# Mamba decays in SBUF two units deep, one scan for two states, a second mixer bank, and state sums on GpSimd

## Chip, cores and metric

One core of a Trainium2 chip runs the kernel. The metric is the device time of one execution in microseconds (us). Five engines work side by side, each through its own queue in order: TensorE (PE), VectorE (DVE), ScalarE (ACT), GpSimd (POOL) and SyncE (SP, which issues most DMAs). They meet only at semaphores.

## What is computed

Eight sequences of 512 tokens with 256 features go through four layers, each followed by a residual sum and a layer norm: a Mamba mixer, a mixture of 16 experts (4 chosen) with a shared expert, a second state-space mixer with 16 states, and a mixture of 8 experts (2 chosen). All arithmetic is fp32. What the change touches is the recurrence of the Mamba mixer, with 512 channels and 16 states for each:

```
def step(h, inp):
    d_t, B_t, C_t, x_t = inp
    dA = jnp.exp(d_t[..., None] * A)
    h = h * dA + d_t[..., None] * B_t[:, None, :] * x_t[..., None]
    y_t = jnp.sum(h * C_t[:, None, :], axis=-1)
    return (h, y_t)
```

In the second mixer the decay is one number for each channel and state (`sigA`), the same at every token, and the 16 states are summed over the channels by a matmul with a column of ones.

## The kernel before

The mixers run one after another in the order m0 m1 m2 m3 m4 s0 m5 m6 s1 s2 m7 s3 s4 s5 s6 s7 (m: Mamba, s: second mixer, with the number of the sequence). A Mamba mixer is 32 **units**: a unit is two states of one block of 128 channels, over 512 tokens. A second mixer is 16 units. Four consecutive Mamba units are the eight states of half a channel block. Between the units lie the pieces of the neighbouring mixers (projections `in`, `xpj`, `dt`, `z`, `out`; norms, routing, dispatch, combining) and the subs `f` of the expert stages. A planner writes one global order, `ORDER`, from fixed costs (`COST`, `SUB_COST`), and each engine walks through that same order and issues its own part of each piece. The order doesn't change here, nor do the costs.

A Mamba unit k before the change:

- ACT (`decays`, L838) writes the two decays exp(delta * A) to the PSUM banks `da0` and `da1`, one state in each. There is one bank for each state, so ACT waits until DVE has multiplied the state that was scanned in that bank (`bank_free`).
- POOL (`scan_input`, L748) multiplies u by the two rows of B into `ub`, 128x1024, a ring of four units. It waits until the unit four earlier has been summed by PE (`reduced`).
- DVE (`scan`) takes for each of the two states a scan of 512 tokens (L1059) that reads the PSUM decays and `ub` and writes back to PSUM, and then a product with the row of C (L1063) that reads PSUM and writes `ub`.
- POOL (`add_pair`, L756) adds the two states of the unit, 128x512, one piece later.
- PE (`sum_states`, L1304) adds four units in the bank `y_ps` by matmuls with the identity, two instructions to a unit, two pieces later.
- DVE (`take_y`, L1072 to L1078) takes the finished bank into `y`.

In a second mixer ACT copies the constant decays to `da0` and `da1` (L842), DVE scans each state into `ub` (L1057), and PE sums them (L1312).

PSUM has eight banks: `da0`, `da1`, `y_ps`, `mix`, `o_ps` and three of `gu_ps` for the experts' first product. All projections, transposes and router products of the mixers go through the one bank `mix`: PE waits in `fill` until the last user of `mix` has been drained (`mix_drained`). On POOL `scan_input(k + 1)` is issued before `add_pair(k - 1)`. POOL also issues the indirect DMAs that scatter rows to the experts (L790) and gather them back (L806).

Of the kernel before, what the change touches and what calls it, by code (L numbers as in the profile page):

```python
# [52 lines left out]
UNIT_RING, GU_RING, DN_RING, XS_RING, YO_RING, H_RING, TX_RING, BANKS = 4, 3, 3, 6, 3, 3, 3, 3  # L53
# [202 lines left out]
PAIRED = {}  # L256
# [33 lines left out]
_pair, _sums = 0, 0  # L290
for _kind, _b in MIXERS:
    for _k in range(UM if _kind == "m" else US):
        number(UNIT, (_kind, _b, _k))
        PAIRED[_kind, _b, _k] = _pair
        if _kind == "m":
            _pair, _sums = _pair + 1, _sums + 1
        else:
            _sums += 2
        RED[_kind, _b, _k] = _sums
# [4 lines left out]
for _p in ORDER:  # L304
# [4 lines left out]
    if _p[0] in ("u", "su"):  # L309
        _kind, _b, _k = ("m" if _p[0] == "u" else "s"), _p[1], _p[2]  # L310
        if _kind == "m" and _k < UM and _k % 4 == 0:
            number(BANK_Y, ("m", _b, _k // 4))
# [79 lines left out]
def state_bank(v, j):  # L392
    return 2 * v + j


def build(nc, d):
    with ExitStack() as ctx:
# [38 lines left out]
        ub = sb("ub", [P, UNIT_RING, 2, L])  # L436
        xp0 = sb("xp0", [P, 2, L])
# [40 lines left out]
        da = [ps(f"da{i}") for i in range(2)]  # L478
        y_ps, mix, o_ps = ps("y_ps"), ps("mix"), ps("o_ps")
# [21 lines left out]
        mix_filled, mix_drained = sem("mix_filled"), sem("mix_drained")  # L501
# [4 lines left out]
        da_done, bx_done, bank_free = sem("da_done"), sem("bx_done"), sem("bank_free")  # L506
        paired, reduced, y_drained = sem("paired"), sem("reduced"), sem("y_drained")
# [39 lines left out]


        def units_scanned(v):
            return 2 * (v + 1)  # L550
# [8 lines left out]
        def _(sp):  # L559
# [14 lines left out]
            def piece(p):  # L574
# [26 lines left out]
                elif name == "rows":  # L601
                    (kind, b), half, what, slot = p[1:]
                    last = ROWS_BEFORE[p]
                    if last:
                        v, by_c = last
                        if by_c:
                            sp.wait_ge(bank_free, units_scanned(v))
# [12 lines left out]
                elif name == "xpj":  # L620
                    b = p[1]
                    sp.wait_ge(mix_drained, MIX[p] + 1)
# [101 lines left out]
        def _(pool):  # L724
            nc.gpsimd.memset(gat[:], 0.0)
            nc.gpsimd.memset(eps_b[:], EPS)
            nc.gpsimd.memset(ones_e[:], 1.0).then_inc(prep_pool, 1)

            def scan_input(kind, b, k):
                v = UNIT[kind, b, k]  # L730
                if v >= UNIT_RING:
                    former = unit_before(v)
                    pool.wait_ge(reduced, RED[former])
# [6 lines left out]
                else:  # L740
# [3 lines left out]
                    if k == 0:  # L744
                        pool.wait_ge(mix_drained, MIX["xp", b, KD - 1] + 1)
# [810 lines left out]
```

## Time and profile before

| | us |
|---|---|
| median of 3 runs | 3686.34 (3684.25 to 3689.5) |
| the profiled execution's own time | 3696.3 |
| its span, first to last instruction | 3694.5 |

| | PE | DVE | ACT | POOL |
|---|---|---|---|---|
| busy us | 2633.4 | 2281.7 | 1261.8 | 1635.5 |
| share of the span | 71% | 62% | 34% | 44% |

The mean granted clock of TensorE is 0.829 of full speed. No engine is busy throughout; the work is a chain that goes from engine to engine in a fixed order. The first Mamba unit is scanned at 72 us, the last near 2595 us; the last second mixer ends near 3415 us, and expert stages and combining fill the rest.

### The profile page before, as it was taken

The numbers are of one execution on the slowest core, as the hardware profiler recorded it, in microseconds if no ns is written. First come the engines' busy times: TensorE is split into PE (matmuls) and PEld (weight loads), VectorE is DVE, ScalarE is ACT, GpSimd is POOL, SyncE is SP. The second block draws the span as 40 slices with busy tenths as digits, with TensorE's granted clock in tenths as the row PEclk, the third lists the DMA queues.
The fourth block names the chain that finished last, engine by engine and source line by source line (L and its number), as shares of the span: only waits on it lengthen the run. The fifth ranks groups of instructions, "written<-read, shape, count | busy, mean of one in ns | idle before, by whom it ended". The sixth has DMA issues, their size and how long they took to land.

```text
span 3694.5 us, 33044 instructions
## 1 busy us (share of the span) xinstructions
PE 2633.4 (71%) x8218; PEld 1428.9 (39%) x8218; DVE 2281.7 (62%) x3764; ACT 1261.8 (34%) x2468; POOL 1635.5 (44%) x1063
## 2 busy tenths in 40 slices
PE   3555675654677657877757688857778869797876
PEld 1124343322445424453424433533435333343544
DVE  4977558774557775686697645677555545545232
ACT  2242243241244332442433234334332434423222
POOL 2755346455345454453465542465443253433010
PEclk6567886866888878898878898879989879988898
DMA  8122552113556324685542354665645566666576
GB/s 281 52 75 82 182 174 69 64 51 125 182 175 196 111 66 149 202 263 171 181 136 98 129 181 141 222 200 187 224 164 177 176 193 212 209 225 228 185 266 221
DMA packets 318043, 611.99 MB, mean 166 GB/s; under 512 B 35360, under 2 KB 163488, under 8 KB 317728
## 3 DMA queue, kind: packets, MB, share of 16 engines
q1 hardware_dynamic: 299424, 559.53, 46.7%
q0 software_dynamic: 18432, 50.36, 4.1%
q8 instruction: 70, 1.15, 0.1%
q14 instruction: 117, 0.96, 0.1%
HBM read 509.08 MB, written 100.66 MB: 165 GB/s over the span
## 4 chain that ended last, share of the span: by engine, by line
PE 33%; DVE 21%; issue 15%; DMA 10%; POOL 9%; ACT 3%; SPq 2%; DVEq 0%; POOLq 0%; ACTq 0%
PE gu_ps L1457 8%; DVE da L1059 7%; PE o_ps L1477 4%; DMA gu_w<-gu_in 4%; POOL ub L748 4%; PE mix L1293 4%; PE y_ps L1312 4%; POOL xs_dram L790 3%; PE gu_ps L1450 3%; DVE ub L1063 2%; PE y_ps L1304 2%; DVE r L1204 2%; DMA ys_dram<-yo 2%; POOL gat L806 2%; PE gu_ps L1426 1%
## 5 line engine op out<-in xcount | busy, mean ns | idle before, releaser
L748 POOL TENSOR_TENSOR ub<-u_buf,b_rows 128x1024 f32<-128x1024 f32 x256 | 605.1, 2364 | 566.0 <-PE y_ps L1304 416.8
L1457 PE MATMUL gu_ps<-gu_w,tx 128*128 128x352 f32 (+1 forms) x1604 | 725.9, 579 | 48.9 <-DMA gu_w<-gu_in 48.1
L1059 DVE TENSOR_TENSOR_SCAN da<-da,ub 128x512 f32<-128x512 f32 x512 | 625.6, 1222 | 134.6 <-ACT da L838 92.4
L1304 PE MATMUL y_ps<-ub,par 128*128 128x512 f32 x512 | 365.0, 814 | 446.8 <-POOL ub L756 237.7
L838 ACT ACTIVATE da<-delta,par 128x512 f32<-128x512 f32 x512 | 345.5, 691 | 467.3 <-DVE ub L1063 466.8
L756 POOL TENSOR_TENSOR ub<-ub 128x512 f32<-128x512 f32 x256 | 326.7, 1276 | 347.3 <-DVE ub L1063 346.9
L1477 PE MATMUL o_ps<-dn_w,tx 88*128 88x256 f32 (+1 forms) x1604 | 440.4, 399 | 51.5 <-issue 49.5
L1026 DVE SCALAR_TENSOR_TENSOR tanh_f<-tanh_f,gu_ps 128x256 f32<-128x256 f32 (+1 forms) x497 | 188.4, 379 | 464.6 <-ACT tanh_f L858 463.5
L865 ACT COPY tx<-gu_ps 128x512 f32<-128x512 f32 (+1 forms) x426 | 218.4, 513 | 591.4 <-PE gu_ps L1434 380.1
L1477 PEld LDWEIGHTS o_ps<-dn_w,tx 88*128 88x128 f32 (+1 forms) x1604 | 317.3, 201 | 236.9 <-issue 183.1
L1457 PEld LDWEIGHTS gu_ps<-gu_w,tx 128*128 128x128 f32 x1604 | 304.1, 211 | 221.0 <-issue 125.0
L1057 DVE TENSOR_TENSOR_SCAN ub<-da,ub 128x512 f32<-128x512 f32 x256 | 297.6, 1205 | 113.8 <-ACT da L842 96.6
L1063 DVE TENSOR_TENSOR ub<-da,c_rows 128x512 f32<-128x512 f32 x512 | 353.6, 691 | 22.2 <-DMA c_rows<-bc_dram 4.7
L1304 PEld LDWEIGHTS y_ps<-ub,par 128*128 128x128 f32 x512 | 110.1, 243 | 608.5 <-POOL ub L756 203.7
L806 POOL DMA_INDIRECT gat<-ys_dram,slots x192 | 184.3, 960 | 324.3 <-DMA ys_dram<-yo 188.9
L1426 PE MATMUL gu_ps<-par,h 128*88 128x128 f32 (+1 forms) x802 | 171.6, 298 | 200.9 <-DVE h L1033 200.9
L858 ACT ACTIVATE tanh_f<-gu_ps 128x256 f32<-128x256 f32 (+1 forms) x497 | 178.1, 359 | 359.8 <-PE gu_ps L1450 222.1
L1312 PE MATMUL y_ps<-ub,par 128*16 128x512 f32 x512 | 266.4, 652 | 18.8 <-DVE ub L1057 18.8
L790 POOL DMA_INDIRECT xs_dram<-xg,slots x192 | 187.1, 975 | 209.1 <-DVE slots L1195 156.6
L1426 PEld LDWEIGHTS gu_ps<-par,h 128*88 128x88 f32 (+1 forms) x802 | 97.4, 140 | 404.8 <-issue 387.5
L851 ACT COPY yo<-o_ps 128x256 f32<-128x256 f32 x302 | 111.9, 371 | 398.0 <-PE o_ps L1477 256.4
L1450 PE MATMUL gu_ps<-xgT,gu_w 128*128 128x256 f32 x768 | 194.7, 404 | 49.2 <-DMA gu_w<-sgu_in 41.2
(137 smaller groups left out, 3133.4 us busy)
## 6 DMA issues: line engine op xcount, KB each, us to landing
dn_w<-dn_in SPq DMA_DIRECT2D x401, 256.0 KB, 3.5
gu_w<-gu_in SPq DMA_DIRECT2D x198, 512.0 KB, 5.1
gu_w<-gu_in SPq DMA_DIRECT2D x203, 352.0 KB, 4.3
xs<-xs_dram SPq DMA_DIRECT2D x302, 128.0 KB, 3.5
ys_dram<-yo SPq DMA_DIRECT2D x302, 128.0 KB, 3.3
b_rows<-bc_dram SPq DMA_DIRECT2D x64, 512.0 KB, 5.5
c_rows<-bc_dram SPq DMA_DIRECT2D x64, 512.0 KB, 5.8
gu_w<-sgu_in SPq DMA_DIRECT2D x48, 512.0 KB, 4.2
```

Source lines behind the costliest of these rows:

```text
L748: nc.gpsimd.tensor_tensor(ub[:, v % UNIT_RING], src.to_broadcast([P, 2, L]), rows[what][:, slot], ALU.mult).then_inc(bx_done, 1)
L756: nc.gpsimd.tensor_tensor(x[:, 0], x[:, 0], x[:, 1], ALU.add).then_inc(paired, 1)
L790: nc.gpsimd.indirect_dma_start(xs_dram[layer][g % 2], bass.IndirectOffsetOnAxis(ap=slots[layer][:, g, at:at + 1], axis=0), xg[:, MIXER_NO[ ...
L838: nc.scalar.activation(da[j][:], delta[:, c], ACT.Exp, scale=neg_a[:, c, s:s + 1]).then_inc(da_done, 1)
L1059: link(nc.vector.tensor_tensor_scan(da[j][:], da[j][:], x, 0.0, ALU.mult, ALU.add))
L1063: nc.vector.tensor_tensor(x, da[j][:], rows["c"][:, slot, j], ALU.mult).then_inc(bank_free, 1)
L1304: nc.tensor.matmul(y_ps[:], ident, ub[:, v % UNIT_RING, 0], start=(k % 4 == 0), stop=(k % 4 == 3)).then_inc(reduced, 1)
L1312: nc.tensor.matmul(y_ps[0:NST, :], onecol[:, NST - 1 - st:2 * NST - 1 - st], ub[:, v % UNIT_RING, j], start=(k == 0 and j == 0), stop=(k = ...
L1426: last = nc.tensor.transpose(bank[0:n, j * P:(j + 1) * P], h[:, no % H_RING, j * n:(j + 1) * n], ident)
L1450: last = nc.tensor.matmul(bank[:, which * D:(which + 1) * D], w[:, lo:lo + P], xgT[:, k, s.n * D:(s.n + 1) * D], start=(k == 0), stop=(k = ...
L1457: last = nc.tensor.matmul(bank[:, 0:n], tx[:, (first - 2) % TX_RING, 1, k], w[:, k * n:(k + 1) * n], start=(k == 0), stop=(k == KD - 1))
L1477: last = nc.tensor.matmul(o_ps[:, 0:D], tx[0:rows_n, (i - 1) % TX_RING, 0, j], w[0:rows_n, j * D:(j + 1) * D], start=(s.first and j == 0), ...
```

## The change

Decays go to an SBUF ring of two units, `da[:, m % 2, j, :]`. The first decay of the second state is zero (a `memset` at the start, and ACT writes from token 1 on), so that one scan over 1024 elements goes through both states; it reads `da` and `ub` in SBUF and writes `ub`. One product of 1024 elements with the rows of C follows. POOL sums: from the second unit of four on it adds the unit to `acc` (128x1024), and after the fourth it adds the halves of `acc` into `y_sum` (128x512). PE no longer takes part in the Mamba sums. `take_y` reads `y_sum` and `y`, both in SBUF. In the second mixers the copies by ACT are gone: the scan reads one decay of SBUF with a step of zero. The freed banks become a second `mix` bank and a fourth of `gu_ps`. The memory that the software DMA queue keeps in SBUF for descriptors is set to 4096 bytes of each partition.

```diff
-UNIT_RING, GU_RING, DN_RING, XS_RING, YO_RING, H_RING, TX_RING, BANKS = 4, 3, 3, 6, 3, 3, 3, 3
+UNIT_RING, GU_RING, DN_RING, XS_RING, YO_RING, H_RING, TX_RING, BANKS = 4, 3, 3, 6, 3, 3, 3, 4
+MIX_BANKS, DA_RING = 2, 2
...
+        def additions(b, k):
+            return 3 * QUAD[b, k] + max(k % 4, 1)
+        def mix_at(p):
+            return mix_ps[MIX[p] % MIX_BANKS]
+        def drained(p):
+            return mix_drained[MIX[p] % MIX_BANKS]
+        def uses(p):
+            return MIX[p] // MIX_BANKS + 1
...
             def scan_input(kind, b, k):
                 v = UNIT[kind, b, k]
                 if v >= UNIT_RING:
                     former = unit_before(v)
-                    pool.wait_ge(reduced, RED[former])
+                    if former[0] == "m":
+                        pool.wait_ge(added, additions(*former[1:]))
+                    else:
+                        pool.wait_ge(reduced, RED[former])
...
-            def add_pair(kind, b, k):
-                v = UNIT[kind, b, k]
-                pool.wait_ge(bank_free, units_scanned(v))
-                x = ub[:, v % UNIT_RING]
-                nc.gpsimd.tensor_tensor(x[:, 0], x[:, 0], x[:, 1], ALU.add).then_inc(paired, 1)
+            def add_unit(b, k):
+                q = QUAD[b, k]
+                pool.wait_ge(unit_done, UNIT["m", b, k] + 1)
+                x = ub[:, UNIT["m", b, k] % UNIT_RING]
+                if k % 4 == 1:
+                    pool.wait_ge(summed, q)
+                    nc.gpsimd.tensor_tensor(acc[:], ub[:, UNIT["m", b, k - 1] % UNIT_RING], x, ALU.add).then_inc(added, 1)
+                elif k % 4:
+                    pool.wait_ge(added, additions(b, k - 1))
+                    nc.gpsimd.tensor_tensor(acc[:], acc[:], x, ALU.add).then_inc(added, 1)
+                if k % 4 == 3:
+                    pool.wait_ge(added, additions(b, k))
+                    pool.wait_ge(y_taken, q)
+                    nc.gpsimd.tensor_tensor(y_sum[:], acc[:, 0], acc[:, 1], ALU.add).then_inc(summed, 1)
...
+            def decays(b, k):
+                m = mamba_unit(b, k)
+                act.wait_ge(delta_done, 2 * MAMBA_NO[b] + 1 + (k // 4 == CB - 1))
+                act.wait_ge(scanned, max(m - DA_RING + 1, 0))
+                c = (k // 4) % 4
                 for j in range(2):
+                    s = 8 * (k // 16) + 2 * (k % 4) + j
+                    nc.scalar.activation(da[:, m % DA_RING, j, j:], delta[:, c, j:], ACT.Exp,
+                                         scale=neg_a[:, c, s:s + 1]).then_inc(da_done, 1)
...
+            def scan(b, k):
+                v, m = UNIT["m", b, k], mamba_unit(b, k)
+                x = ub[:, v % UNIT_RING]
+                dve.wait_ge(da_done, 2 * (m + 1))
+                dve.wait_ge(bx_done, v + 1)
+                nc.vector.tensor_tensor_scan(flat(x), flat(da[:, m % DA_RING]), flat(x), 0.0, ALU.mult,
+                                             ALU.add).then_inc(scanned, 1)
+                dve.wait_ge(scanned, m + 1)
+                half, slot = k // 16, k % 4
+                dve.wait_ge(rows_loaded["c", slot], 16 * ROWS_NO["rows", ("m", b), half, "c", slot])
+                nc.vector.tensor_tensor(x, x, rows["c"][:, slot], ALU.mult).then_inc(unit_done, 1)
+            def scan_ssm(b, k):
+                v = UNIT["s", b, k]
+                dve.wait_ge(bx_done, v + 1)
                 for j in range(2):
+                    x, s = ub[:, v % UNIT_RING, j], 2 * (k // 2) + j
+                    last = nc.vector.tensor_tensor_scan(x, decay[:, k % 2, s:s + 1].to_broadcast([P, L]), x, 0.0,
+                                                        ALU.mult, ALU.add)
+                last.then_inc(unit_done, 1)
...
-                    nc.vector.scalar_tensor_tensor(y[:, c], xc[:, c], d_m[:, c:c + 1], y_ps[:], ALU.mult,
-                                                   ALU.add).then_inc(y_drained, 1)
+                    nc.vector.scalar_tensor_tensor(y[:, c], xc[:, c], d_m[:, c:c + 1], y_sum[:], ALU.mult,
+                                                   ALU.add).then_inc(y_taken, 1)
...
+                    link(nc.vector.tensor_tensor(y[:, c], y[:, c], y_sum[:], ALU.add))
+                    dve.wait_ge(drained(("z", b, c)), uses(("z", b, c)))
+                    nc.vector.tensor_tensor(y[:, c], y[:, c], z_g[:], ALU.mult).then_inc(y_taken, 1)
...
             def fill(p):
-                pe.wait_ge(mix_drained, MIX[p])
+                pe.wait_ge(drained(p), MIX[p] // MIX_BANKS)
...
-                elif name == "u" and 2 <= p[2] < UM + 2:
-                    sum_states("m", p[1], p[2] - 2)
...
-    nc = bacc.Bacc("TRN2", target_bir_lowering=False, num_devices=1)
+    nc = bacc.Bacc("TRN2", target_bir_lowering=False, num_devices=1, dynamic_dma_scratch_size=4096)
```

Where a drain of `mix` also told PE that a result was ready in SBUF, PE now waits for it by name (before `dt`, `rt`, `sdl` and `so`).

## Rows read from the trace of the kernel before

**Rows 1.** The page: busy time, share of the span and instructions of each engine.
```profile
span 3694.5 us, 33044 instructions
PE 2633.4 (71%) x8218; PEld 1428.9 (39%) x8218; DVE 2281.7 (62%) x3764; ACT 1261.8 (34%) x2468; POOL 1635.5 (44%) x1063
```
**Rows 2.** The page: chain that ended last, share of the span by engine.
```profile
PE 33%; DVE 21%; issue 15%; DMA 10%; POOL 9%; ACT 3%; SPq 2%; DVEq 0%; POOLq 0%; ACTq 0%
```
**Rows 3.** Windows, one to a Mamba mixer: length; busy time (instructions) PE, PEld, DVE, ACT, POOL; clock.
```profile
72.00:250.00 178.00, 92.28 (x112) 27.69 (x112) 148.06 (x167) 63.75 (x91) 123.33 (x70) 0.61 0.22 79
250.00:555.00 305.00, 203.76 (x665) 124.73 (x666) 198.17 (x306) 101.98 (x197) 137.17 (x85) 0.80 0.43 133
775.00:1117.00 342.00, 213.22 (x690) 130.09 (x691) 199.94 (x315) 103.73 (x201) 153.05 (x101) 0.76 0.42 136
1505.00:1828.00 323.00, 246.26 (x826) 143.75 (x825) 218.29 (x359) 129.01 (x267) 148.34 (x94) 0.87 0.64 207
2307.00:2606.00 299.00, 218.35 (x732) 125.08 (x730) 209.03 (x347) 112.89 (x238) 164.52 (x110) 0.87 0.65 212
sum 2113.00, PE 1387.40 PEld 790.06 DVE 1513.11 ACT 745.14 POOL 1103.83; mean PE 173.42 PEld 98.76 DVE 189.14 ACT 93.14 POOL 137.98
```
**Rows 4.** Groups by line: busy, mean ns of one, idle before and its releaser.
```profile
L748 POOL TENSOR_TENSOR ub<-u_buf,b_rows 128x1024 f32<-128x1024 f32 x256 | 605.1, 2364 | 566.0 <-PE y_ps L1304 416.8
L1059 DVE TENSOR_TENSOR_SCAN da<-da,ub 128x512 f32<-128x512 f32 x512 | 625.6, 1222 | 134.6 <-ACT da L838 92.4
L1304 PE MATMUL y_ps<-ub,par 128*128 128x512 f32 x512 | 365.0, 814 | 446.8 <-POOL ub L756 237.7
L756 POOL TENSOR_TENSOR ub<-ub 128x512 f32<-128x512 f32 x256 | 326.7, 1276 | 347.3 <-DVE ub L1063 346.9
L1057 DVE TENSOR_TENSOR_SCAN ub<-da,ub 128x512 f32<-128x512 f32 x256 | 297.6, 1205 | 113.8 <-ACT da L842 96.6
L1063 DVE TENSOR_TENSOR ub<-da,c_rows 128x512 f32<-128x512 f32 x512 | 353.6, 691 | 22.2 <-DMA c_rows<-bc_dram 4.7
```
**Rows 5.** Waits over the span: total, times, longest.
```profile
POOL ub L748 <- PE y_ps L1312: 487.9, 58, 42.5
DVE front_t L1009 <- PE mix L1293: 115.8, 28, 14.9
DVE xg L1269 <- PE mix L1413: 76.0, 16, 6.5
DVE xg L1248 <- PE mix L1357: 46.9, 13, 7.9
```
**Rows 6.** Scans of line 1059 in m0's first half and m6's second: duration, first and last start.
```profile
L1059 DVE TENSOR_TENSOR_SCAN da<-da,ub x35: 1220/1220/1232, 72.0 to 137.4; 128x512 f32<-128x512 f32 x35
...
L1059 DVE TENSOR_TENSOR_SCAN da<-da,ub x32: 1211/1220/1232, 1974.0 to 2044.7; 128x512 f32<-128x512 f32 x32
```
**Rows 7.** Lines 1222, 1204, 1165, 1063: minimum, median and maximum ns; first and last start.
```profile
L1222 DVE SCALAR_TENSOR_TENSOR xc<-front_t x32: 680/683/7581, 26.6 to 2257.0; 128x512 f32<-128x512 f32 x32
...
L1204 DVE SCALAR_TENSOR_TENSOR r<-gat,wts,r x192: 458/485/5268, 1171.8 to 3685.5; 128x256 f32<-128x256 f32 x192
...
L1165 DVE TENSOR_TENSOR_SCAN inc<-par,tot x10: 223/358/2125, 307.1 to 3459.8; 128x64 f32<-128x64 f32 x5, 128x128 f32<-128x128 f32 x3, 128x32 f32<-128x32 f32 x2
...
L1063 DVE TENSOR_TENSOR ub<-da,c_rows x512: 690/691/693, 73.3 to 2594.0; 128x512 f32<-128x512 f32 x171
```
**Rows 8.** Timeline near 1436 us, POOL, then DVE: start, duration, instruction.
```profile
1436.63 2.35 POOL L748 TENSOR_TENSOR ub<-xp,c_rows 128x1024 f32<-128x1024 f32 x1
1438.92 2.34 POOL L748 TENSOR_TENSOR ub<-x2T,c_rows 128x1024 f32<-128x1024 f32 x1
1441.22 2.34 POOL L748 TENSOR_TENSOR ub<-xp,c_rows 128x1024 f32<-128x1024 f32 x1
...
1436.54 7.58 DVE L1222 SCALAR_TENSOR_TENSOR xc<-front_t 128x512 f32<-128x512 f32 x1
```
**Rows 9.** Timeline near 185 us: DVE and POOL meet.
```profile
183.94 2.35 POOL L748 TENSOR_TENSOR ub<-u_buf,b_rows 128x1024 f32<-128x1024 f32 x1 [5.87 <-PE y_ps L1304]
...
185.37 1.47 DVE L1222 SCALAR_TENSOR_TENSOR xc<-front_t 128x512 f32<-128x512 f32 x1
...
186.25 1.71 POOL L756 TENSOR_TENSOR ub<-ub 128x512 f32<-128x512 f32 x1
```
**Rows 10.** Timeline near 230 us: 1536 elements on DVE; DMA issues: the gathers, us to landing.
```profile
230.20 1.76 DVE L1228 SCALAR_TENSOR_TENSOR delta<-delta,front_t 128x1536 f32<-128x1536 f32 x1 [3.91 <-ACT front_t L906]
...
gat<-ys_dram,slots POOLq DMA_INDIRECT x192, 3.7
```

More of the change, by code:

```diff
@@ L255 @@
 UNIT = {}
-PAIRED = {}
+QUAD = {}
 RED = {}
@@ L436, in build @@
         ub = sb("ub", [P, UNIT_RING, 2, L])
+        da = sb("da", [P, DA_RING, 2, L])
+        acc = sb("acc", [P, 2, L])
+        y_sum = sb("y_sum", [P, L])
         xp0 = sb("xp0", [P, 2, L])
@@ L476, in build @@
         table = sb("table", [1, N_TABLE], I32)
-        da = [ps(f"da{i}") for i in range(2)]
-        y_ps, mix, o_ps = ps("y_ps"), ps("mix"), ps("o_ps")
+        y_ps, o_ps = ps("y_ps"), ps("o_ps")
+        mix_ps = [ps(f"mix{i}") for i in range(MIX_BANKS)]
         gu_ps = [ps(f"gu_ps{i}") for i in range(BANKS)]
@@ L500, in build @@
         hid_loaded = [sem(f"hid_loaded{i}") for i in range(2)]
-        mix_filled, mix_drained = sem("mix_filled"), sem("mix_drained")
+        mix_filled = sem("mix_filled")
+        mix_drained = [sem(f"mix_drained{i}") for i in range(MIX_BANKS)]
         tanh_done, silu_done = sem("tanh_done"), sem("silu_done")
@@ L869, in piece @@
                 name = p[0]
+                mix = mix_at(p) if p in MIX else None
                 if name == "f":
@@ L1211, in piece @@
                 name = p[0]
+                mix = mix_at(p) if p in MIX else None
                 if name == "f":
@@ L1323, in piece @@
                 name = p[0]
+                mix = mix_at(p) if p in MIX else None
                 if name == "f":
@@ L1330, in piece @@
                     pe.wait_ge(x_loaded[no % 2], 16 * (no // 2 + 1))
-                    project(w_in, m * P, [x_in[:, no % 2, k] for k in range(KD)], KD).then_inc(mix_filled, 1)
+                    project(mix, w_in, m * P, [x_in[:, no % 2, k] for k in range(KD)], KD).then_inc(mix_filled, 1)
                 elif name == "xpj":
@@ L1335, in piece @@
                     pe.wait_ge(silu_done, MAMBA_NO[b] * CB + CB)
-                    project(w_x, 0, [xc[:, k] for k in range(CB)], CB, XD).then_inc(mix_filled, 1)
+                    project(mix, w_x, 0, [xc[:, k] for k in range(CB)], CB, XD).then_inc(mix_filled, 1)
                 elif name == "dt":
@@ L1348, in piece @@
                     fill(p)
-                    project(w_in, DI + c * P, [x_in[:, MAMBA_NO[b] % 2, k] for k in range(KD)], KD).then_inc(mix_filled, 1)
+                    project(mix, w_in, DI + c * P, [x_in[:, MAMBA_NO[b] % 2, k] for k in range(KD)], KD).then_inc(mix_filled, 1)
                 elif name == "out":
@@ L1364, in piece @@
                     pe.wait_ge(ln_done[user], n + 1)
-                    turn(ln_buffer(kind, b), k)
+                    turn(mix, ln_buffer(kind, b), k)
                 elif name == "ctr":
@@ L1392, in piece @@
                     if m == 0:
-                        pe.wait_ge(mix_drained, MIX["ctr", b, KD - 1] + 1)
-                    project(w_pin, m * P, [x2T[:, b % 2, k] for k in range(KD)], KD).then_inc(mix_filled, 1)
+                        pe.wait_ge(drained(("ctr", b, KD - 1)), uses(("ctr", b, KD - 1)))
+                    project(mix, w_pin, m * P, [x2T[:, b % 2, k] for k in range(KD)], KD).then_inc(mix_filled, 1)
                 elif name == "sdl":
```

177 lines of the change are left out of this document (72 added, 105 removed).

## The prediction, made before the changed kernel ran

> **What bounds the kernel now.** I began with the page's busy shares: PE 71%, DVE 62%, POOL 44%, ACT 34% [rows 1]. No engine is full, so I went on to the chain that ended last: PE holds a third of it, DVE a fifth, issue 15%, DMA 10%, POOL 9% [rows 2]. That is a chain that hops between engines, and what an edit is worth has to be read where it acts. The Mamba units lie between 72 us and 2606 us in eight mixers, 2113 us in all [rows 3], or 8.25 us for each of the 256 units. There DVE is busy 1513 us of 2113, POOL 1104, PE 1387.
>
> Reading the starts of the first scan of each unit (line 1059, two scans to a unit, 512 from 72.0 us on) shows two kinds. In **short units** the next unit starts less than 8.2 us later: 158 units, 806 us together, 5.1 us each. At their densest DVE alone sets the pace: 35 scans from 72.0 to 137.4 us are 3.85 us a unit, and 32 scans from 1974.0 to 2044.7 are 4.56 [rows 6]; two scans and two products are 2 x (1.22 + 0.69) = 3.82 [rows 4]. In **long units** (98, 1307 us, 13.3 us each) expert subs, routing or projections lie between two scans. Most lie in m1, m3, m5 and m7, where DVE idles 1269 - 825 = 444 us, mostly for PE's results directly or through ACT [rows 3].
>
> Two waits suggest the edit: POOL waits 417 us for PE's sums of Mamba units, and ACT's one-deep decay banks make DVE wait 92 us [rows 4].
>
> **What I take as the decisive row.** Line 1222 reads two SBUF operands on DVE. Its median is 0.68 us, its longest is 7.58 us [rows 7]. The timeline shows why: it starts at 1436.54, POOL runs three products back to back until 1443.56, and the instruction ends 0.56 us after them [rows 8]. It did nothing until POOL was through, and 0.56 us is about its whole data time. Line 1204 is alike, 0.49 against 5.27. A scan is no exception: line 1165, also with both operands in SBUF, goes from 0.22 (32 elements) up to 2.13 us [rows 7], and the long ones lie beside POOL's products. Against that stands line 1063, 512 times between 0.690 and 0.693 us [rows 7], though POOL was at work during nearly half of them: its first operand is in PSUM. So on DVE an instruction with two SBUF operands and a POOL product exclude one another, and one with a PSUM operand is free of it. Before the change all Mamba scans and products are of the free kind. After it all are of the other.
>
> The Trainium skill says the same with a sharper edge ("SBUF — State Buffer", "Who interferes with whom"): whichever comes first holds the shared pair of ports for its whole instruction. The trace agrees for DVE's wait, but where POOL comes second its record of a 512-element sum is 1.71 us instead of 1.27, 0.44 more beside a 0.68 us instruction [rows 4, 9], so a part of each instruction does lie under the other's.
>
> **Part 1, DVE's work in a unit.** One scan of 1024 in place of two of 512: the shortest scan of line 1165 is 0.223 us for 32 elements and that of 512 is 1.220, so 2.08 ns an element, and 1024 take 2.28 us [rows 6, 7]. The product: 512 elements 0.683 us, 1536 elements 1.76, so 1.05 ns an element and 1.22 us for 1024 [rows 7, 10]. Together 3.50 us, against the 3.82 above. Gain 0.32 us a unit, wherever DVE is on the path.
>
> **Part 2, POOL's work in a unit.** Before, 2.364 + 1.276 = 3.64 us [rows 4]. After, for four units: four inputs, three sums of 1024, one of 512. Neither the sum of 1024 nor an in-place sum with `acc` is in the trace; the input product of the same size with SBUF operands is the nearest row, so I take that. By records 7 x 2.36 + 1.28 = 17.8, or 4.45 us a unit. Back to back POOL starts its products 2.29 and 2.30 us apart [rows 8], which gives 7 x 2.30 + 1.24 = 17.3, or 4.33. I take 4.33.
>
> The skill's "Perfetto Trace Analysis", "GPSIMD Engine Instruction", advises to time POOL by the distance between starts and not by the records. Here the two differ by 0.12 us a unit, and 158 units at one or the other differ by 19 us.
>
> **Part 3, the two together.** POOL's input k+1 and sum k-1 are in order, and the sum needs DVE's unit k-1; it can't run further ahead than one unit. So a unit takes DVE's 3.50 us plus the larger of POOL's 4.33 us and whatever else DVE does or waits for in that unit (its expert and projection work reads PSUM and can lie beside POOL). The floor is 3.50 + 4.33 = 7.83; less about 0.13 for what a blocked instruction still hides (0.68 - 0.55, the tail in rows 8): **7.7 us**. The bounds are 7.4 (0.4 hidden, from the 0.44 that POOL's record grew for 0.68 of DVE) and 7.95 (records, nothing hidden).
> Short units: 158 x 7.7 - 806 = +411 us (bounds +363 and +450).
> Long units: the floor is covered; DVE's gain is 98 x 0.32 = -31 us.
>
> **Part 4, PE.** The matmuls of line 1304 go: 365 us of 1387 in the Mamba stages, 1.43 us a unit [rows 3, 4]. In a short unit that's worth nothing now. In a long unit DVE often waits for PE. Bounds: 0, if DVE waits for latencies; and 444 us, all idling of DVE in the four long mixers, 4.5 us for each of 98 units. I take 1.0 us, less than the matmuls themselves, since only part of the long units wait for PE: -98 us.
>
> **Part 5, banks.** DVE waits 116 + 76 + 47 = 239 us for a product in `mix` [rows 5]. With a second bank PE can fill ahead where it waited for the drain, but not where it waits for DMA, for a norm or for its place in the order. I take a quarter, -60 us, for `mix` and the fourth `gu_ps` bank together (bounds 0 and -150). The waits on named results that PE gets in place of the shared count come at the same points in the order: nothing.
>
> **Part 6, other instructions that now collide.** `take_y` has 96 instructions of some 0.7 us that read PSUM before and two SBUF operands after: at most 66 us of new exclusion. Line 1222, norms and combining collide more often as POOL is busier. I take +30 (0 to +80). What queues behind a blocked scan on DVE are expert gates, and behind these PE; in long units POOL has usually finished by then, so I put nothing for it here and keep it as a rival.
>
> **Part 7, second mixers.** ACT's 256 copies go, and with them DVE's waits of 97 us [rows 4]. In exchange scan and POOL input exclude one another, 2.41 + 2.36 us of a unit that lasts some 9 us, so that they meet in part of the units. POOL's input is released by PE (488 us of waiting [rows 5]) and not by DVE, and stays so. I take 0 (from -80 to +80). ACT for the Mamba decays can work two units ahead; that removes the 92 us, but in short units they vanish in the floor, and in long ones they are in the 1.0 us.
>
> **Sum**: 411 - 31 - 98 - 60 + 30 + 0 = +252 us. Made against the profiled execution, 3696 + 252 = 3948; that execution is 10 us over the median of the runs, so for the median 3686 + 252 = **3938 us**. Long mixers hardly change, and m0, m2, m4 and m6 carry nearly all of it.
>
> **Rivals.**
> A. *The scan doesn't collide*, only the products do (a scan takes its second operand at half the pace of a product, and the seven-fold rows are of products; against it line 1165). Then a unit's floor is 1.22 + 4.33 = 5.55 us. Rereading the 256 distances with that floor and 0.3 off the longer ones gives about +100, and with the credits of parts 4 and 5 about -60: 3686 to 3730, say 3720 with part 6.
> B. *PE's relief decides: faster.* The place is the 98 long units: DVE, ACT and PE hand expert subs round, and PE's sums, which wait for POOL's pair sums, stand in the middle of PE's queue. If these waits held back all of DVE's idling, 444 us come off in place of 98 and 150 in place of 60: 411 - 31 - 444 - 150 + 30 = -184, or 3502; at 4 us a unit and banks at 60 it is -42. It turns into a gain from 3.6 us saved in each long unit. For it speaks that PE waits 238 us for POOL's pair sums [rows 4]; against it that the wait beside another's is no gain, and that 3.6 is over twice the matmuls. I give it 3640.
> C. *The collisions spread.* A blocked scan (up to 4.6 us, two POOL instructions on end) holds back a gate, the gate PE, and PE the next ACT step; the credits of parts 4 and 5 fail and each long unit lengthens by 1 us: 411 - 31 + 98 + 80 + 80 = +638, at the far end; half way between it and the forecast, 4130.
> D. *Descriptor memory*: if 4096 bytes let only one indirect DMA be outstanding, each of 384 takes 3.7 us to landing instead of about 1 on POOL [rows 10]: up to +1000. No row bears on it, and gathers come in groups of at most four.
>
> **Chances and range.** Forecast 0.63, A 0.09, B 0.09, C 0.16, D 0.03. The range takes the bounds of part 3 and part 4 and half of C: 3740 to 4150; B, D and the rest of C lie outside. About 0.2% (7 us) is what a measurement here can tell from no change. Faster: B and a little of A, 0.10; same 0.02; slower 0.88.
>
> **What would show it.** Right: scans of 1024 with a minimum near 2.28 us but a mean well above 3; products 1.22 at best; m0 near 255 us in place of 178, m1 near 300; POOL's 1024 sums about 2.36 or longer. Wrong: a mean of the scan near its minimum (A), short units under 6 us, or m1, m3, m5 and m7 shorter by over 60 us each (B).

## The result and the profile after

| | before | after |
|---|---|---|
| median us | 3685.3 (3678.1 to 3689.5, 4 runs) | 4062.6 (4060.1 to 4073.7, 4 runs) |
| span of the profiled execution | 3694.5 | 4058.3 |
| mean granted clock of TensorE | 0.829 | 0.775 |

The changed kernel is slower: 1.103 times the time before, 95% interval 1.1005 to 1.1059, +377 us where +252 was forecast. The page of the kernel after, first the span and the busy times (to be read against [rows 1]), then groups by line (against [rows 4]) with busy time, mean ns of one, and idle time before them:

```profile
span 4058.3 us, 31416 instructions
PE 2360.3 (58%) x7706; PEld 1357.6 (33%) x7706; DVE 2869.5 (71%) x3252; ACT 1116.1 (28%) x2212; POOL 2233.4 (55%) x1064
...
L768 POOL TENSOR_TENSOR ub<-u_buf,b_rows 128x1024 f32<-128x1024 f32 x256 | 763.1, 2985 | 258.2 <-DMA b_rows<-bc_dram 172.4
L1079 DVE TENSOR_TENSOR_SCAN ub<-da,ub 128x1024 f32<-128x1024 f32 x256 | 763.1, 2981 | 142.8 <-ACT da L867 84.8
L781 POOL TENSOR_TENSOR acc<-acc,ub 128x1024 f32<-128x1024 f32 x128 | 385.8, 3014 | 345.0 <-DVE ub L1084 345.0
L1084 DVE TENSOR_TENSOR ub<-ub,c_rows 128x1024 f32<-128x1024 f32 x256 | 521.6, 2038 | 10.0 <-DMA c_rows<-bc_dram 1.2
L1091 DVE TENSOR_TENSOR_SCAN ub<-par,ub 128x512 f32<-128x512 f32 x256 | 404.7, 1625 | 36.9 <-POOL ub L768 36.7
```

DVE issues 512 instructions fewer and is busy 588 us longer. Its busy time now holds waiting that no wait of the profile shows. The extremes and medians of the two lines of a unit, from the view by line, say how much:

```profile
L1079 DVE TENSOR_TENSOR_SCAN ub<-da,ub x256: 2260/2292/6383, 72.4 to 2963.7; 128x1024 f32<-128x1024 f32 x128
...
L1084 DVE TENSOR_TENSOR ub<-ub,c_rows x256: 1224/1226/3205, 74.7 to 2967.6; 128x1024 f32<-128x1024 f32 x128
```

Left alone they take 2.26 and 1.22 us, as worked out (2.28 and 1.22). Their means are 2.98 and 2.04, so on average 0.72 + 0.81 us a unit is time in which the instruction has been issued and stands. By the medians at least half of them wait for almost nothing; the waiting is in the rest. The timeline of m0 near 100 us, DVE first and then POOL, shows the two engines take turns:

```profile
99.44 4.42 DVE L1079 TENSOR_TENSOR_SCAN ub<-da,ub 128x1024 f32<-128x1024 f32 x1
103.90 3.19 DVE L1084 TENSOR_TENSOR ub<-ub,c_rows 128x1024 f32<-128x1024 f32 x1
107.01 3.34 DVE L1079 TENSOR_TENSOR_SCAN ub<-da,ub 128x1024 f32<-128x1024 f32 x1
110.39 3.19 DVE L1084 TENSOR_TENSOR ub<-ub,c_rows 128x1024 f32<-128x1024 f32 x1
...
98.40 3.32 POOL L768 TENSOR_TENSOR ub<-u_buf,b_rows 128x1024 f32<-128x1024 f32 x1
101.68 4.32 POOL L781 TENSOR_TENSOR acc<-acc,ub 128x1024 f32<-128x1024 f32 x1
106.08 2.12 POOL L785 TENSOR_TENSOR y_sum<-acc 128x512 f32<-128x512 f32 x1
108.17 4.33 POOL L768 TENSOR_TENSOR ub<-u_buf,b_rows 128x1024 f32<-128x1024 f32 x1
```

The scan that starts at 99.44 ends at 103.86, 2.14 us after POOL's input, whose record ends at 101.72; that is nearly the 2.26 us of a scan alone. POOL's sum, issued at 101.68, ends at 106.00, 2.14 us after that scan. Both records look "busy"; each is half waiting. In the windows of the mixers (those of [rows 3], the columns the same) it looks like this:

```profile
72.00:326.00 254.00, 37.74 (x49) 12.07 (x49) 250.68 (x103) 62.94 (x92) 221.52 (x69) 0.55 0.15 55
326.00:671.00 345.00, 180.84 (x601) 120.17 (x602) 243.13 (x243) 100.23 (x196) 196.82 (x86) 0.72 0.38 119
...
sum 2485.00, PE 1144.12 PEld 719.82 DVE 2011.38 ACT 731.17 POOL 1657.21; mean PE 143.02 PEld 89.98 DVE 251.42 ACT 91.40 POOL 207.15
```

The Mamba mixers take 2485 us in place of 2113, which is all of the loss: the second mixers together are 5 us shorter and the rest 3 us. m0 takes 254 us in place of 178 with DVE "busy" 99% of it. PE waits longer for DVE's gates, first before, then after:

```profile
PE gu_ps L1426 <- DVE h L1033: 200.9, 87, 19.2
```

```profile
PE gu_ps L1458 <- DVE h L1059: 431.4, 142, 20.3
```

The distances between the units' first scans, sorted by what they were before as in the prediction (the long units' change is the remainder of the Mamba stages):

| us, sum over the units | before | after |
|---|---|---|
| 158 short Mamba units | 806 | 1126 (7.13 each) |
| 98 long Mamba units | 1307 | 1358 (13.86 each) |
| second mixers | 1230 | 1225 |

### The profile page after: what moved, and what is told of

Same layout as the page of the kernel before. It is cut to its first block, busy times and chain, and to the rows that moved or that the text cites. A ratio compares the mean times of both kernels' runs of the same rounds, so it can differ in the third digit from the quotient of the medians.

```text
span 4058.3 us, 31416 instructions
## 1 busy us (share of the span) xinstructions
PE 2360.3 (58%) x7706; PEld 1357.6 (33%) x7706; DVE 2869.5 (71%) x3252; ACT 1116.1 (28%) x2212; POOL 2233.4 (55%) x1064
## 4 chain that ended last, share of the span: by engine, by line
DVE 19%; PE 19%; issue 17%; POOL 10%; DMA 8%; ACT 2%; SPq 1%; POOLq 0%; DVEq 0%; ACTq 0%
DVE ub L1079 7%; PE gu_ps L1489 6%; POOL xs_dram L819 3%; DMA gu_w<-gu_in 3%; POOL ub L768 3%; PE o_ps L1509 3%; POOL gat L835 2%; DVE ub L1091 2%; PE y_ps L1340 2%; PE mix L1328 2%; DVE r L1238 2%; DMA gat<-ys_dram,slots 1%; PE gu_ps L1482 1%; POOL acc L781 1%; PE gu_ps L1458 1%
## 5 line engine op out<-in xcount | busy, mean ns | idle before, releaser
L768 POOL TENSOR_TENSOR ub<-u_buf,b_rows 128x1024 f32<-128x1024 f32 x256 | 763.1, 2985 | 258.2 <-DMA b_rows<-bc_dram 172.4
L1079 DVE TENSOR_TENSOR_SCAN ub<-da,ub 128x1024 f32<-128x1024 f32 x256 | 763.1, 2981 | 142.8 <-ACT da L867 84.8
L1489 PE MATMUL gu_ps<-gu_w,tx 128*128 128x352 f32 (+1 forms) x1604 | 771.2, 610 | 59.3 <-DMA gu_w<-gu_in 58.3
L781 POOL TENSOR_TENSOR acc<-acc,ub 128x1024 f32<-128x1024 f32 x128 | 385.8, 3014 | 345.0 <-DVE ub L1084 345.0
L1084 DVE TENSOR_TENSOR ub<-ub,c_rows 128x1024 f32<-128x1024 f32 x256 | 521.6, 2038 | 10.0 <-DMA c_rows<-bc_dram 1.2
L867 ACT ACTIVATE da<-delta,par 128x512 f32<-128x512 f32 (+1 forms) x512 | 338.8, 716 | 458.1 <-DVE ub L1079 458.0
L1091 DVE TENSOR_TENSOR_SCAN ub<-par,ub 128x512 f32<-128x512 f32 x256 | 404.7, 1625 | 36.9 <-POOL ub L768 36.7
L835 POOL DMA_INDIRECT gat<-ys_dram,slots x192 | 212.8, 1108 | 305.9 <-DMA ys_dram<-yo 187.8
L1328 PE MATMUL mix<-x_in,par 128*128 128x512 f32 x256 | 157.5, 756 | 312.1 <-DMA x_in<-xT_in 205.6
L819 POOL DMA_INDIRECT xs_dram<-xg,slots x192 | 219.1, 1141 | 213.6 <-DVE slots L1229 155.3
L1238 DVE SCALAR_TENSOR_TENSOR r<-gat,wts,r 128x256 f32<-128x256 f32 x192 | 150.0, 782 | 171.2 <-DMA gat<-ys_dram,slots 120.7
```

What stands on the lines that cost most here:

```text
L768: nc.gpsimd.tensor_tensor(ub[:, v % UNIT_RING], src.to_broadcast([P, 2, L]), rows[what][:, slot], ALU.mult).then_inc(bx_done, 1)
L781: nc.gpsimd.tensor_tensor(acc[:], acc[:], x, ALU.add).then_inc(added, 1)
L819: nc.gpsimd.indirect_dma_start(xs_dram[layer][g % 2], bass.IndirectOffsetOnAxis(ap=slots[layer][:, g, at:at + 1], axis=0), xg[:, MIXER_NO[ ...
L835: nc.gpsimd.indirect_dma_start(gat[:, n % 2, k, :], None, ys_dram[layer][g], bass.IndirectOffsetOnAxis(ap=slots[layer][:, g, at:at + 1], a ...
L867: nc.scalar.activation(da[:, m % DA_RING, j, j:], delta[:, c, j:], ACT.Exp, scale=neg_a[:, c, s:s + 1]).then_inc(da_done, 1)
L1079: nc.vector.tensor_tensor_scan(flat(x), flat(da[:, m % DA_RING]), flat(x), 0.0, ALU.mult, ALU.add).then_inc(scanned, 1)
```

## The experiments

Ratios are against the kernel before, timed beside them. First each part of the change is taken back or taken alone, then single terms are tested, then two candidates.

### Only the second mixers changed

From the changed kernel: PSUM decays as below, pair sums on POOL, PE's sums, one `mix` bank, three `gu_ps` banks. What is left of the change is this, against the kernel before:

```diff
-                        nc.scalar.copy(da[j][:], decay[:, c, s:s + 1].to_broadcast([P, L])).then_inc(da_done, 1)
...
-                        nc.vector.tensor_tensor_scan(x, da[j][:], x, 0.0, ALU.mult, ALU.add).then_inc(bank_free, 1)
+                    nc.vector.tensor_tensor_scan(x, decay[:, k % 2, s:s + 1].to_broadcast([P, L]), x, 0.0,
+                                                 ALU.mult, ALU.add).then_inc(unit_done, 1)
```

> The kernel before but for the second mixers: decays of the Mamba units in PSUM, pair sums on GpSimd, TensorE's sums, one mixer bank, three expert banks; only the second mixers scan with decays read from SBUF, without ScalarE's copies. The run with PSUM decays and GpSimd's sums had its second mixers 45 us longer than before with the same banks. If that is the exclusion of scan and GpSimd input in the second mixers, this is 3720 to 3750 us, with the Mamba stages unchanged. If it came from GpSimd's sums or from waits elsewhere, it is within 10 us of the kernel before or faster by the copies (3660 to 3695 us).

Measured: 3741.3 us, ratio 1.0146 (1.0118 to 1.0173), +56 us. The second mixers lengthen by 50 us (1230 to 1280), the Mamba stages stay (2114 to 2104). Their scan has a decay with step zero in SBUF (one number, read again for every token) and is still shut out by POOL:

```profile
L1081 DVE TENSOR_TENSOR_SCAN ub<-par,ub 128x512 f32<-128x512 f32 x256 | 397.4, 1597 | 38.6 <-POOL ub L768 38.6
```

1.597 us in place of 1.205 [rows 4], 100 us for 256; ScalarE's copies were the cheaper way. This run already has the 4096 bytes of descriptor memory and the waits on named results, and its Mamba stages are no longer for them.

### And GpSimd sums four units, decays in PSUM

The edit is shown against the changed kernel, here and in the runs below down to the sums on PE:

```diff
-                nc.vector.tensor_tensor_scan(flat(x), flat(da[:, m % DA_RING]), flat(x), 0.0, ALU.mult,
-                                             ALU.add).then_inc(scanned, 1)
...
+                for j in range(2):
+                    dve.wait_ge(da_done, 2 * m + j + 1)
+                    x = ub[:, v % UNIT_RING, j]
+                    link(nc.vector.tensor_tensor_scan(da[j][:], da[j][:], x, 0.0, ALU.mult, ALU.add))
...
+                    nc.vector.tensor_tensor(x, da[j][:], rows["c"][:, slot, j], ALU.mult).then_inc(unit_done, 1)
```

> The changed kernel with the Mamba decays and states back in two PSUM banks, one scan and one product for each state as before, and so one mixer bank and three expert banks again; GpSimd's sums of four units and the second mixers' SBUF decays stay. Exclusion theory (two-SBUF-operand work on VectorE and GpSimd's products shut each other out, and that is the loss): scans and products go back to a flat 1.22 and 0.69 us, GpSimd needs 4.33 us a unit beside them, short units about 4.6 to 5.3 us, time 3620 to 3740 us. Rival (GpSimd's longer sums, 4.33 in place of 3.64 us a unit, are the loss by themselves): most of it stays, above 3950 us. Rival (the change of PE's work or its lower clock): also stays, above 3950 us. Its distance from the kernel before also prices TensorE's relief without any collision: I expect -100 to 0 us in the long units.

Measured: 3878.4 us, ratio 1.0518 (1.0472 to 1.0563). That is above the range of the exclusion theory and below that of both rivals. The mechanism shows in the rows of this run: the scans are flat again, with POOL busier than in the kernel before (1901 us in place of 1636).

```profile
L1080 DVE TENSOR_TENSOR_SCAN da<-da,ub x512: 1198/1221/1232, 72.7 to 2758.2; 128x512 f32<-128x512 f32 x171
```

Against the kernel with the second mixers alone changed it is 137 us slower: short units 913 in place of 810 us, long ones 1338 in place of 1295. So sums of four units on GpSimd cost time without any collision of the units' scans; the readers of `y_sum`, which now have two SBUF operands, are part of it (71 us over their quickest, in all), and no run takes the rest apart. For the long units I had expected up to 100 us less by TensorE's relief; they are longer in spite of it. I had priced this edit only through the floor.

### And the decays in SBUF, old banks

```diff
-UNIT_RING, GU_RING, DN_RING, XS_RING, YO_RING, H_RING, TX_RING, BANKS = 4, 3, 3, 6, 3, 3, 3, 4
-MIX_BANKS, DA_RING = 2, 2
+UNIT_RING, GU_RING, DN_RING, XS_RING, YO_RING, H_RING, TX_RING, BANKS = 4, 3, 3, 6, 3, 3, 3, 3
+MIX_BANKS, DA_RING = 1, 2
```

> The changed kernel with one mixer bank and three expert banks, the two freed PSUM banks unused. By the prediction's term for the banks 60 us slower, 4120 us. If the engines are held by VectorE and GpSimd instead, as the longer wait of TensorE for VectorE suggests, 0 to 25 us slower. Rival (running ahead hurts, a filled bank early means worse order): faster than 4050 us.

Measured: 4179.3 us, ratio 1.1319 (1.1282 to 1.1356). Two readings. Against PSUM decays with the same banks and the same sums, SBUF decays with one scan cost 301 us: 207 in the short units (913 to 1120), 95 in the long ones (1338 to 1433). Against the changed kernel the two banks are worth 117 us, twice what I had put: 48 in the second mixers, 75 in the long units, nothing in the short ones.

### Which bank

The same with `BANKS = 4, MIX_BANKS = 1`.

> The changed kernel with one mixer bank but four expert banks, which splits the 117 us that both were worth together. In the second mixers 48 us of it, in the long Mamba units 75 us, none in the short ones. If the mixer bank is worth most (TensorE fills the next product while VectorE or ScalarE drains the last): 4140 to 4175 us. If the expert bank is: 4075 to 4110 us. I lean to the first.

Measured: 4164.0 us, ratio 1.1278 (1.1247 to 1.131). The second `mix` bank, with four expert banks, is worth 101 us. The 15 us that are left for the fourth expert bank can't be told from nothing: the intervals of the two runs overlap. The waits for products in `mix` say where the 101 us come from: from this run to the changed kernel DVE's fall from 287 to 207 us and ACT's from 513 to 358 us.

### Half of the exclusion taken away

```diff
+        h_ps = ctx.enter_context(nc.psum_tensor("h_ps", [P, 2, L], F32))
...
-                nc.vector.tensor_tensor_scan(flat(x), flat(da[:, m % DA_RING]), flat(x), 0.0, ALU.mult,
+                nc.vector.tensor_tensor_scan(flat(h_ps), flat(da[:, m % DA_RING]), flat(x), 0.0, ALU.mult,
...
-                nc.vector.tensor_tensor(x, x, rows["c"][:, slot], ALU.mult).then_inc(unit_done, 1)
+                nc.vector.tensor_tensor(x, h_ps[:], rows["c"][:, slot], ALU.mult).then_inc(unit_done, 1)
```

> The changed kernel with one mixer bank and three expert banks, and the scan writing its states to two PSUM banks that the product then reads; so only the scan still has two SBUF operands, and the product (1.22 us) has one. To be read against the run with these banks and all in SBUF, 4179 us. Exclusion theory: products flat at about 1.23 us, the scans blocked more often than before, short units from 7.1 to 5.9 to 6.6 us, long units lose half of their blocking: 3980 to 4100 us. Rival (the scan alone collides, the product's blocking was only shifted from it): no less than 4150 us.

Measured: 4069.9 us, ratio 1.1034 (1.0993 to 1.1075), 109 us less than with all in SBUF; short units 6.65 us, long ones 45 us less together. The groups of scan and product with all in SBUF and these banks, then in this run:

```profile
L1079 DVE TENSOR_TENSOR_SCAN ub<-da,ub 128x1024 f32<-128x1024 f32 x256 | 757.6, 2959 | 178.5 <-ACT da L867 120.6 <-POOL ub L768 57.6
...
L1084 DVE TENSOR_TENSOR ub<-ub,c_rows 128x1024 f32<-128x1024 f32 x256 | 505.9, 1976 | 10.8 <-DMA c_rows<-bc_dram 2.0
```

```profile
L1082 DVE TENSOR_TENSOR_SCAN h_ps<-da,ub 128x1024 f32<-128x1024 f32 x256 | 796.0, 3110 | 206.1 <-ACT da L869 132.1 <-POOL ub L770 68.7
...
L1087 DVE TENSOR_TENSOR ub<-h_ps,c_rows 128x1024 f32<-128x1024 f32 x256 | 313.5, 1225 | 11.2 <-DMA c_rows<-bc_dram 2.4
```

The product goes from 1.98 to a flat 1.225 us, with the same size, the same c_rows and the same engine beside it: only its first operand was moved, from SBUF to PSUM. The scan, whose two inputs stayed in SBUF, waits as before (3.11 in place of 2.96 us). That its output went to PSUM didn't help it. This run shows the cause most directly, and rival A (only the products collide) falls with it.

### GpSimd's share

Sums cut to 8 columns (this leaves most of the sum over the states out); every wait stays:

```diff
-                    nc.gpsimd.tensor_tensor(acc[:], acc[:], x, ALU.add).then_inc(added, 1)
+                    nc.gpsimd.tensor_tensor(acc[:, :, 0:8], acc[:, :, 0:8], x[:, :, 0:8], ALU.add).then_inc(added, 1)
```

> The changed kernel with GpSimd's sums cut to 8 columns, so the sums over the states are left out but every instruction and wait stays. Exclusion theory: the floor of a unit falls from 3.5 + 4.33 to about 3.5 + 2.3 + 0.3, short units from 7.1 to 5.6 to 6.2 us, long units lose part of their blocking as well, time 3780 to 3900 us. Rival (the inputs alone already cause most of the blocking, since the sums run while VectorE does other work): above 3980 us. Rival (no exclusion, GpSimd is simply the longest engine): 3690 us or less.

Measured: 3773.8 us, ratio 1.0221 (1.0186 to 1.0255), 289 us less than the changed kernel: 184 in the short units (5.97 us each), 102 in the long ones. That is a few us below the expected range. This run makes GpSimd's own work shorter together with its exclusion of DVE, so it can't part the two; the run before does.

With PE's sums and POOL's pair sums back, all else as changed:

```diff
-                    nc.gpsimd.tensor_tensor(acc[:], acc[:], x, ALU.add).then_inc(added, 1)
+                nc.gpsimd.tensor_tensor(x[:, 0], x[:, 0], x[:, 1], ALU.add).then_inc(added, 1)
...
+                    nc.tensor.matmul(y_ps[:], ident, ub[:, UNIT["m", b, k] % UNIT_RING, 0], start=(k % 4 == 0),
+                                     stop=(k % 4 == 3)).then_inc(summed, 1)
```

> The changed kernel with TensorE's sums back: GpSimd adds the two states of a unit (512 elements) and TensorE adds four units in PSUM, as before; SBUF decays, the single scan and product, two mixer banks and four expert banks stay. Exclusion theory: GpSimd needs 3.54 in place of 4.33 us a unit, short units 6.3 to 6.6 us, the reads of the sum go to PSUM again, TensorE has 1.43 us a unit more: 3900 to 3990 us, so still over 200 us slower than the kernel before. Rival (GpSimd's sums are the loss): 3720 us or less.

Measured: 3949.0 us, ratio 1.0695 (1.066 to 1.073), short units 6.53 us. 114 us less than with GpSimd's sums, and 7% over the kernel before: the SBUF decays lose by themselves, even with two more banks.

### TensorE's relief, from both sides

The kernel with the second mixers alone changed, PE's Mamba sums cut to 8 columns in three units of four (most of the sum is left out):

```diff
-                    nc.tensor.matmul(y_ps[:], ident, ub[:, UNIT["m", b, k] % UNIT_RING, 0], start=(k % 4 == 0),
-                                     stop=(k % 4 == 3)).then_inc(summed, 1)
+                    n = 8 if k % 4 else L
+                    nc.tensor.matmul(y_ps[:, 0:n], ident, ub[:, UNIT["m", b, k] % UNIT_RING, 0, 0:n], start=True,
+                                     stop=True).then_inc(summed, 1)
```

> The same kernel with TensorE's sums of the Mamba units cut from 512 to 8 columns in three units of four (most of the sum is left out; all waits stay), which takes some 1.0 of its 1.43 us a unit away. By the prediction's term for TensorE's relief (1.0 us in each of 98 long units) it is 60 to 100 us faster than the kernel with the second mixers alone changed. If TensorE's matmuls stand beside other work and only their waits count, it is 0 to 25 us faster.

Measured: 3766.3 us, ratio 1.0211 (1.0175 to 1.0247), where the kernel with whole sums has 1.0146 (1.0118 to 1.0173). Less work for TensorE, and not faster: 25 us slower by the medians, with intervals that lie just apart. The sums' own matmuls fall from 367 to 189 us, but PE's busy time only from 2642 to 2548 us, as the other matmuls got slower. Granted clock and an expert group, first with whole sums, then with short ones:

```profile
core 0: 3735.7 us, clock 0.827
L1490 PE MATMUL gu_ps<-gu_w,tx 128*128 128x352 f32 x812 | 314.7, 516 | 24.7 <-DMA gu_w<-gu_in 24.6
```

```profile
core 0: 3761.3 us, clock 0.798
L1491 PE MATMUL gu_ps<-gu_w,tx 128*128 128x352 f32 x812 | 331.4, 538 | 33.1 <-DMA gu_w<-gu_in 33.1
```

The other side: the changed kernel with matmuls that nobody needs in the places of the old sums.

```diff
+                elif name == "u" and 2 <= p[2] < UM + 2:
+                    b, k = p[1], p[2] - 2
+                    if k == 0:
+                        pe.wait_ge(y_drained, len([x for x in MIXERS[:MIXER_NO["m", b]] if x[0] == "s"]))
+                    nc.tensor.matmul(y_ps[:], ident, w_in[:, 0, 0:L], start=True, stop=True)
```

> The changed kernel with one useless product (identity by 512 columns of a weight, into the bank that the second mixers use, read by nobody) at each place where TensorE summed a Mamba unit before: 256 products, two matmul instructions each, some 365 us of TensorE work more. Nobody waits for them. Clock theory (taking the sums from TensorE lowered the granted clock, and the slower matmuls ate the relief): the clock rises from 0.775 to 0.81 or above, the experts' 352-column matmuls go from 0.550 to about 0.53 us, and the time falls by 20 to 60 us, to 4005 to 4045 us. Rival (TensorE's own time counts, as the prediction's relief of 1.0 us a long unit had it): 40 to 100 us slower, 4100 us or more. No effect, within 10 us of 4063: TensorE isn't on the path at all.

Measured: 4070.0 us, ratio 1.1021 (1.0999 to 1.1043), the same as the changed kernel's 1.1032 within either interval. The 352-column matmul of the experts in the changed kernel (clock 0.775), then in this run:

```profile
L1489 PE MATMUL gu_ps<-gu_w,tx 128*128 128x352 f32 x812 | 339.8, 550 | 31.9 <-DMA gu_w<-gu_in 31.6
```

```profile
core 0: 4076.5 us, clock 0.802
L1494 PE MATMUL gu_ps<-gu_w,tx 128*128 128x352 f32 x812 | 327.6, 533 | 34.3 <-DMA gu_w<-gu_in 34.1
```

The clock rises from 0.775 to 0.802, a little less than expected, and the matmul falls from 0.550 to 0.533 us, as the clock theory says, but the time doesn't follow; nor does it rise as the rival has it. So 277 us of added matmul time are free here. That the lower clock cost the 25 us of the run before is a guess from its rows, and not shown: this run, made to show it, came out level.

### The depth of the decays

`DA_RING = 1`.

> The changed kernel with decays one unit deep in place of two. ScalarE then makes both decays (1.4 us) only after the scan of the unit before, while VectorE has its product (1.2 to 2.0 us) and GpSimd's turn in between. Exclusion theory: the decays lie under the product and the blocking, 0 to 40 us slower (4063 to 4100). Rival (depth is what the change rests on): over 100 us slower.

Measured: 4080.6 us, ratio 1.1053 (1.1024 to 1.1081), 18 us slower by the medians, and the intervals overlap. The second unit of decays is worth little. That its lead disappears under DVE's turns with POOL fits this and is not shown.

### Two candidates

From the kernel before, without any part of the change: PE adds both states of a unit, POOL no pair.

```diff
-                    pe.wait_ge(paired, PAIRED[kind, b, k] + 1)
-                    nc.tensor.matmul(y_ps[:], ident, ub[:, v % UNIT_RING, 0], start=(k % 4 == 0),
-                                     stop=(k % 4 == 3)).then_inc(reduced, 1)
+                    pe.wait_ge(bank_free, units_scanned(v))
+                    for j in range(2):
+                        last = nc.tensor.matmul(y_ps[:], ident, ub[:, v % UNIT_RING, j], start=(k % 4 == 0 and j == 0),
+                                                stop=(k % 4 == 3 and j == 1))
+                    last.then_inc(reduced, 1)
```

> The kernel before without GpSimd's pair sums: TensorE adds both states of each unit, four matmul instructions in place of two. A candidate for a faster kernel: GpSimd needs 2.36 in place of 3.64 us a unit, and a hand-over of the chain goes; TensorE needs 1.43 us a unit more. If waits for GpSimd's pair sum (238 us of TensorE's idling) are on the path: 3600 to 3670 us. If TensorE's time is: 3700 to 3790 us. I lean to the second for the long units and to the first for the short ones, 3660 to 3730 us.

Measured: 3695.2 us (10 runs), ratio 1.0021 (1.0005 to 1.0038): no gain.

The same in the Mamba mixers other than m0 and m2, chosen by the lengths of the mixers in the run before (`PAIRING = (0, 2)` keeps the pair sums there):

> The kernel before with TensorE adding both states of a unit, without GpSimd's pair sums, in the Mamba mixers other than m0 and m2, where that was slower. A candidate for a faster kernel: from the mixers' lengths in the run with it everywhere (m3 -8, m1 -4, m4 -3, m5 and m6 -1 to -2, the second mixers -15), 3660 to 3680 us. If those differences lie within the spread of runs: 3680 to 3700 us, no change.

Measured: 3672.3 us (3656.7 to 3683.2, 10 runs), ratio 0.9951 (0.9932 to 0.9971). 0.5% faster than the kernel before, small, with an interval that leaves out 1, and the only version here that beats it. It goes the opposite way to the change: more on TensorE, less on GpSimd, decays left in PSUM.

## Why the prediction came out as it did

**The way and the main cause: right.** Scans and products with two SBUF operands and POOL's products and sums exclude one another, and this outweighs all that the change gains. The result, 4062.6 us, lies in the range, but nearer to rival C (4130) than to the forecast (3938). The steps from the kernel before to the changed one, each the difference of two medians:

| step | us |
|---|---|
| second mixers scan with SBUF decays | 3741.3 - 3685.8 = +56 |
| GpSimd sums four units, TensorE none | 3878.4 - 3741.3 = +137 |
| Mamba decays in SBUF, one scan | 4179.3 - 3878.4 = +301 |
| a second `mix` and a fourth `gu_ps` bank | 4062.6 - 4179.3 = -117 |

**Parts 1 and 2: right.** 2.26 and 1.22 us alone against 2.28 and 1.22; POOL's sum of 1024 elements has a least record of 2.33 us against 2.36 taken from the input.

**Part 3, short units: too much.** +320 measured, +411 forecast, 7.13 us a unit and not 7.7, below the lower bound of 7.4. The floor itself holds where units stand close: the 110 short units that follow another short one take 7.64 us each (7.57 us in the timeline above). The 47 that follow a long one take 5.98 us, where they took 5.34 before. I had counted one floor for each short unit, and nothing for what a long neighbour lends it; that POOL gets its input done ahead there is my reading of it. m0's 253 us, "near 255", is partly luck: 7 of its 32 units are long.

**Parts 3 and 6, long units: the step that failed.** "The floor is covered" and "in long units POOL has usually finished by then". It hasn't: in the long units of the changed kernel the scans average 2.86 and the products 1.76 us, 1.14 us over their quickest, 112 us for 98 units, and taking the exclusion away gives back 95 us there. The part of rival C that I had put outside the forecast belonged in it: its blocked scans, not its failing banks. "Long mixers hardly change" fell with this step. m1 takes 345 us and not "near 300", and m1, m3, m5 and m7 together bring 116 us of the loss. PE's wait for gates grows by this in part only: it is 210 us with the second mixers alone changed, 327 with GpSimd's sums of four units, 416 with SBUF decays too, and 431 in the changed kernel.

**Part 4, TensorE's relief: missed.** -98 us forecast. Taking half of the matmuls' time away with all waits left in place gave none of it (+25), and putting them back cost nothing (+7, within the noise). In the Mamba stages PE's busy time fell by 1387 - 1144 = 243 us for 365 us of matmuls removed. A removed wait isn't excluded by these runs, but the long units are no shorter than before in any run with GpSimd's whole sums.

**Part 5, banks: too small.** -60 forecast, -117 measured, 101 of it the mixers' bank. The term was sized from DVE's waits for `mix` alone. They fell by 80 us, but ACT's fell by 155 us, and these I had left out.

**Part 6, readers of the sum.** They do collide, with up to 2.8 us for 0.7:

```profile
L1106 DVE TENSOR_TENSOR y<-y,y_sum x32: 678/1930/2824, 245.2 to 2973.4; 128x512 f32<-128x512 f32 x32
```

With lines 1102 and 1108 they stand 83 us over their quickest in the changed kernel. Norms, combining and the line that was 1222 stand 136 us over theirs, where they stood 82 before. That is 137 us more waiting than before in all, against +30 and a bound of +80; how much of it is on the path no run shows.

**Part 7, second mixers.** 0 forecast; -5 measured, but mainly as the sum of +50 (exclusion over the copies that went) and -48 (banks): right by cancelling.

In sum, over the profiled executions (3694.5 to 4058.3, +364 us) and with the old banks: the long units were forecast at -31 - 98 + 30 = -99 us and came to 1433 - 1307 = +126, 225 too cheap, and the second mixers to +43 in place of 0. Against that the short units came to 1120 - 806 = +314, 97 too dear, and the banks to 4058 - 4178 = -120, 60 too dear. 225 + 43 - 97 - 60 = 111, of the 112 us between +252 and +364. So the forecast is as near as it is because errors of both signs offset each other. **Rival B** (relief decides) has nothing for it in these runs. **Rival D** falls: the indirect DMAs of lines 835 and 819 take 1.11 and 1.14 us each where they took 0.96 and 0.98, nowhere near 3.7. **Rival A** falls: the scans average 2.98 us over a least of 2.26, if not "well above 3".

The Trainium skill says that a DVE instruction with at most one SBUF input doesn't contend with GpSimd ("SBUF — State Buffer", "Who interferes with whom"). The rows agree: the product with one input in PSUM takes 1.225 us with POOL beside it. By the same section the one that issues first has the ports for its whole instruction and the other blocks. For the length of the block the trace agrees, 4.42 us for a scan of 2.26. For the order it doesn't always, and the trace decides. First POOL, then DVE:

```profile
2773.49 2.36 POOL L768 TENSOR_TENSOR ub<-u_buf,b_rows 128x1024 f32<-128x1024 f32 x1
2775.80 2.34 POOL L781 TENSOR_TENSOR acc<-acc,ub 128x1024 f32<-128x1024 f32 x1
...
2773.91 6.38 DVE L1079 TENSOR_TENSOR_SCAN ub<-da,ub 128x1024 f32<-128x1024 f32 x1 [0.66 <-ACT da L867]
```

The scan's record starts at 2773.91 and that of POOL's sum at 2775.80, yet the sum gets its turn first: the scan ends at 2780.30, 2.16 us after it.

## What to carry to other kernels

Before an operand of a VectorE instruction goes from PSUM to SBUF, look at what GpSimd does beside it: an instruction with both inputs in SBUF and a GpSimd product or sum take turns, and the wait hides in both engines' busy time. The sign is a group whose mean lies well over its minimum (here 2.98 against 2.26 us). And price a relief of TensorE only after a run that takes the work away and leaves the waits: here 365 us of matmuls less gave nothing that these runs can show, while a second bank for the one that all the mixers' products share gave 101 us. All runs here keep the old global order; none shows what an order planned with the new durations would give back.

## What was not expected

- TensorE's work seems to pay for part of itself in clock (not shown by a run that moves the clock alone): 365 us of matmuls out of the Mamba stages left 243 us less of busy time, and the mean clock went from 0.829 to 0.775; in the candidate with more sums on TensorE it is 0.857.
- An input of a scan with step zero (one number for each partition) counts as an SBUF operand like any other: 1.597 us in place of 1.205.
- When POOL's instructions stand back to back, DVE can wait for more than one of them: the longest scan took 6.38 us for 2.26.
- A second `mix` bank was worth 101 us in the changed kernel. Nothing else that the change did gained as much.
